# Row one-hots of a graph kernel built by forty comparisons with a per-partition number

## What was changed

The four comparisons of two broadcast tensors (each 128 x 1280 elements of 16 bits) become forty comparisons of the table `iota_16` (128 x 128, 16 bits) with one number per partition, a column of `slot_row`. That number is held in 32 bits, so `slot_row` changes its type. The last of each ten instructions raises `row_ready`.

```diff
-        slot_row = sb("slot_row", [P, HT], F16)
+        slot_row = sb("slot_row", [P, HT], F32)
...
             for q in range(DPIECES):
-                cols = slice(q * DSHARE, (q + 1) * DSHARE)
-                dve.tensor_tensor(row_hot[:, cols, :], iota_16[:, None, :].to_broadcast([P, DSHARE, P]),
-                                  slot_row[:, cols, None].to_broadcast([P, DSHARE, P]), ALU.is_equal).then_inc(row_ready, 1)
+                for t in range(q * DSHARE, (q + 1) * DSHARE):
+                    ins = dve.tensor_scalar(row_hot[:, t, :], iota_16[:, :], slot_row[:, t:t + 1], None, ALU.is_equal)
+                ins.then_inc(row_ready, 1)
```

## The computation

```python
deg  = segment_sum(ones, dst)                 # after one more loop is added to every node
norm = dinv[src] * dinv[dst]                  # dinv = rsqrt(deg)
x = x + relu(segment_sum((layernorm(x) @ W)[src] * norm[:, None], dst) + b)
x = x + (gelu((layernorm(x) @ U1) @ V1 + b1) @ U2) @ V2 + b2
```

## The kernel as it stood

| what | us |
| --- | --- |
| measured time, median of 3 (lowest to highest) | 1310.92 (1309.28 to 1310.95) |
| the profiled execution's own time; its span | 1308.98; 1307.1 |
| PE busy over the span | 1248.8 (96%) |
| DVE busy over the span | 1062.4 (81%) |
| ACT copy of `ps_q` (L509), the last that the U1 by V1 matmuls (L977) need from ACT: start, duration | 31.25, 1.02 |
| PE L983 (U2 by V2), 8 matmuls: start, duration | 41.11, 5.13 |
| DVE L741, start; its idle time before (released by ACT L525) | 49.45; 4.26 |
| DVE L783, start; start of the next DVE instruction (L786) | 57.20; 57.40 |
| DVE L798, start; start of the next DVE instruction (L799) | 59.60; 59.73 |
| ACT start of the first of three L503 casts (`w_hi`, k = 5, 6, 7); the three together | 32.46; 2.97 |

### One profiled run, no edit

One profiled execution on the slowest core, in us unless ns is written; L12 is line 12 of the kernel. 1 busy time (PEld: TensorE's weight loads), 2 busy tenths in 40 slices (PEclk: granted clock), 3 DMA queues, 4 the chain that ended last, 5 costly groups with the idle time before them and its releaser, 6 DMA issues. The chain is left out here.

```text
span 1307.1 us, 21601 instructions
## 1 busy us (share of the span) xinstructions
PE 1248.8 (96%) x6530; PEld 1056.5 (81%) x6530; DVE 1062.4 (81%) x2784; ACT 704.6 (54%) x888; POOL 772.4 (59%) x589
## 2 busy tenths in 40 slices
PE   4489999999999999999999999999999999999995
PEld 3368888888888888888888888888888888888883
DVE  8777888888888888888888888888888888888852
ACT  2336555555555555555555555555555555555542
POOL 6546666665666666556666665666666556666532
PEclk9689999999999999999999999999999999999996
DMA  6212222222222222222222222222222222222100
GB/s 233 76 43 68 95 76 80 83 97 83 80 97 82 81 79 95 88 80 81 96 78 82 90 97 80 82 90 84 79 81 98 90 83 81 98 80 82 52 33 34
DMA packets 39958, 109.96 MB, mean 84 GB/s; under 512 B 12428, under 2 KB 13516, under 8 KB 39926
## 3 DMA queue, kind: packets, MB, share of 16 engines
q1 hardware_dynamic: 26022, 89.03, 18.8%
q0 software_dynamic: 13904, 20.55, 5.3%
HBM read 89.48 MB, written 41.00 MB: 100 GB/s over the span
## 5 line engine op out<-in xcount | busy, mean ns | idle before, releaser
L1037 PE MATMUL ps_z<-w_lo,yt_hi 128*128 128x512 f32 x1264 | 508.3, 402 | 0.0
L1037 PE MATMUL ps_z<-w_hi,yt_hi 128*128 128x512 f32 x1264 | 504.6, 399 | 0.8 <-DVE yt_lo L852 0.7
L1037 PE MATMUL ps_z<-w_hi,yt_lo 128*128 128x512 f32 x1264 | 496.0, 392 | 0.0
L409 POOL TENSOR_TENSOR gn_r<-shared,in_tile 128x1024 fp32r<-128x1024 f32 x79 | 189.1, 2394 | 354.0 <-issue 273.9
L1037 PEld LDWEIGHTS ps_z<-w_hi,yt_hi 128*128 128x128 f32 x1264 | 238.0, 188 | 53.6 <-DVE yt_lo L852 1.5
L1037 PEld LDWEIGHTS ps_z<-w_hi,yt_lo 128*128 128x128 f32 x1264 | 238.8, 189 | 46.8
L1037 PEld LDWEIGHTS ps_z<-w_lo,yt_hi 128*128 128x128 f32 x1264 | 239.1, 189 | 39.8
L416 POOL TENSOR_TENSOR xt_r<-shared,xt_r 128x1024 fp32r<-128x1024 f32 x79 | 190.1, 2407 | 111.7 <-ACT shared L566 111.7
L831 DVE TENSOR_TENSOR shared<-ps_z,shared 128x512 f32<-128x512 f32 x158 | 109.3, 692 | 130.1 <-PE ps_z L1037 130.1
L424 POOL TENSOR_TENSOR shared<-shared 128x1024 f32<-128x1024 f32 x79 | 189.2, 2394 | 5.4 <-ACT shared L551 5.4
L557 ACT ACTIVATE shared<-shared,f_bi,f_sc 128x1024 f32<-128x1024 f32 x79 | 98.3, 1245 | 117.3 <-DVE f_bi L792 117.3
(11 more groups left out here) (177 smaller groups left out, 1781.7 us busy)
## 6 DMA issues: line engine op xcount, KB each, us to landing
shared<-in_x SPq DMA_DIRECT2D x78, 512.0 KB, 3.3
out<-shared SPq DMA_DIRECT2D x78, 512.0 KB, 2.6
shared<-in_L_gnn_W SPq DMA_DIRECT2D x8, 512.0 KB, 6.8
shared<-in_x,idx_src POOLq DMA_INDIRECT x79, 4.3
g_dinv<-dinv_dram,idx_dinv POOLq DMA_INDIRECT x79, 3.2
shared<-in_L_ffn_U SPq DMA_DIRECT2D x1, 1024.0 KB, 7.1
shared<-in_L_ffn_V SPq DMA_DIRECT2D x1, 1024.0 KB, 10.6
shared<-in_L_gnn_b SPq DMA_DIRECT2D x1, 512.0 KB, 4.2
```

The source lines that it names most:

```text
L409: pool.tensor_tensor(gn_r[:, :], gn_t, gn_hi_t.bitcast(F32), ALU.subtract).then_inc(gn_lo, 1)
L1037: mm = pe.matmul(ps_z[:, h * H2:(h + 1) * H2], y_part, w_part, start=(k == 0 and part == 0), stop=last)
```

## A guess before measuring

The prediction took TensorE to bound the main loop, so only its start mattered: 1310.9 us plus 5.6 us of prologue loss gave 1316.5 us, 8 times in 10 between 1310.5 and 1319.0 us.

## Timing with the edit

Slower: a run takes 0.65% more time than it did.

The changed kernel takes 1317.95 us (median of 4 runs, 1317.29 to 1318.48), the kernel before in the same comparison 1310.10 us (4 runs). The ratio is 1.0065 with a 95% interval of 1.0051 to 1.0078, so the change costs 7.9 us by the medians, 6.7 to 10.2 us by the interval.

What follows compares the result with a forecast made beforehand.

Steps and rivals of the forecast that it cites:

- The matmuls U1 by V1 follow the last one-hot piece: Prologue: U1 by V1 start at 34.25 us, right after the last one-hot piece is ready at 33.90 us.
- a shift of it moves the end one for one: Prologue: one chain follows the last piece, so its delay passes on in full; at most 2 us can be won.
- Forty comparisons start 0.16 us apart: VectorE, prologue: forty short comparisons take 6.4 us against 5.69 us for the four, a loss of 0.7 us by itself.
- GpSimd's copies slip through: GpSimd, prologue: gather starts near 29.5 us, not 35.35; subtractions fall among the comparisons near 31 and 33.5 us.
- The two subtractions hold VectorE for 4.7 us: Prologue: two GpSimd subtractions, 2.35 us each, hold comparisons until they end, adding 4.7 us.
- The gather may hold VectorE for a further 1 us: Prologue: GpSimd's gather may hold VectorE's comparisons a further 1 us.
- The integer operation behind the comparisons (L629): VectorE, prologue: L629, at 5.39 us for some 0.2 us of work, gets its 5 us back, off the chain.
- The main loop is not touched: Main loop: bound by TensorE and unchanged; only how much later or earlier it begins counts.
- the sum 1310.9 + 5.6 = 1316.5 us: Whole kernel: 1310.9 us before plus 5.6 us lost in the prologue gives the forecast 1316.5 us.
- larger term: Prologue: GpSimd's subtractions holding the forty comparisons, 4.7 us.
- the further 0.2 us: Prologue: the sum adds 5.6 us where comparisons and subtractions were stated as +5.4 us; the gather might add 1 us.

## Looking back

### Why the prediction was right, and the step of it that was wrong

**Main cause of the outcome.** The forty short comparisons of VectorE let two long subtractions of GpSimd start in their midst, and a subtraction under way holds the comparison that meets it until it ends: the comparisons took 11.86 us in place of 5.69, and 5.27 us of that are such holding. With the two subtractions alone made to wait for the comparisons these took 6.63 us, and the matmuls that wait for them (U1 by V1) started at 35.20 us, not 40.41. The changed kernel with its tiles left in their old place shows the price of the prologue as a whole: 6.2 us over before. The second cause is the growth of `slot_row` from 80 to 160 bytes, which moves the tiles behind it by 64 bytes; the kernel before with that shift alone took 1312.62 us against 1309.46 us, 3.2 us more. The ratios of the two kernels (1.0049 and 1.0024) make 1.0073 together; the change measured 1.0065 (1.0051 to 1.0078). The two causes are separated by these runs, but what in the chip makes the shift cost time is not known.

**Point by point.**

- *The matmuls U1 by V1 follow the last one-hot piece, and a shift of it moves the end one for one.* Right: the last piece came 6.16 us later, the matmuls 6.16 us, the VectorE work at the end of that chain 6.19 us. From there to the loop 0.6 us came back in this trace, since VectorE's pause ahead of its first work in the loop was 2.68 us in place of 3.30; in the traces of four kernels that share the prologue of before this pause ranges from 3.1 to 4.1 us, so that part of it is chance.
- *Forty comparisons start 0.16 us apart, 6.4 us in all, 0.7 us more than the four.* Right: 0.1625 us, 6.5 us; with all of GpSimd's work behind them they took 6.59 us, 0.9 us more than the four.
- *GpSimd's copies slip through, so the gather comes near 29.5 us and the subtractions near 31 and 33.5 us, into the comparisons.* Right: 0.18 us for the copy, the gather at 29.85, the subtractions at 31.09 and 33.44 us.
- *The two subtractions hold VectorE for 4.7 us.* Right in kind and slightly small: the comparison due at 30.32 us was already held, 0.8 us ahead of the first subtraction's start, so it came to 5.27 us. The Trainium skill, "SBUF — State Buffer", section "Who interferes with whom", describes a pair of ports of the on-chip memory (SBUF) that VectorE and GpSimd share and that one of them keeps for a whole instruction. It says there that this also meets a VectorE instruction with two inputs in that memory when GpSimd's one reads it. No trace shows the ports, but the holding agrees: in the kernel with forty comparisons of two tensors one start was followed by the next only after 3.22 us and another after 2.39 us, where 0.20 us is the rule.
- *The gather may hold VectorE for a further 1 us.* The further 0.8 us were there, while the gather was under way, but not by the gather alone: with the subtractions put off and the gather in place the row of comparisons lost 0.05 us.
- *The integer operation behind the comparisons (L629), which a subtraction had held, gets its 5 us back, off the chain.* Right: 5.39 us before, 0.20 us after, and the chain was no shorter for it.
- *The main loop is not touched; what counts is how much later or earlier it begins.* This step failed: the sum had no term for the loop. No instruction of the loop changed, but a tile takes 15.365 us in place of 15.318, 3.7 us over the kernel. The prediction gave no weight to the diff's first line, the 32-bit `slot_row`; it moved all later tiles by 64 bytes, and with that shift alone a tile takes 15.367 us.

So the sum 1310.9 + 5.6 = 1316.5 us had its larger term right and lacked 3 us or more for the loop. Its terms as written, 0.7 and 4.7 us, make 5.4; the further 0.2 us has no source of its own, and the gather's "further 1 us" is the only term left for it. That the sum came within 1.5 us of 1317.95 us is in part luck: it started from 1310.92 us, the median of three executions, while beside the other kernels the kernel before took 1309.0 to 1309.5 us in 12 to 16 executions each. That high start made up for about half of what the loop cost.

**What stays open.** Which of the moved tiles matters, and what in the chip makes fourteen matmuls slower, wasn't tried: of the tiles that the fourteen read only `spread` moved, and only two of them read it. Nor was it tried whether other instructions that touch a moved tile at that time slow them. A shift of 96 bytes costs 16 ns a tile and one of 64 bytes 47 ns, so it is not a matter of whether the tiles are moved but to where.

### What to carry to other kernels

Before a long VectorE instruction is cut into short ones, look at what GpSimd has waiting: here the long ones kept GpSimd out, and the short ones let it in, each time for as long as its instruction took. If the cut is wanted, put GpSimd's long instruction behind it by a semaphore; here that took the comparisons from 11.86 to 6.63 us, though the kernel stayed slower than before (1313.64 against 1309.0 us). And a change of one small tile's size is a change of the place of every tile declared after it: keep the others in place, or run the old kernel with the new places before the instructions are blamed.

### What the runs showed of the hardware that was not expected

- With a subtraction queued behind a gather, the hold begins ahead of the start that the profile gives to the subtraction. The comparison that started at 30.16 us never let the next one start until 33.42 us, though the subtraction starts at 31.09 us; in the kernel where no subtraction stood behind the same gather (29.86 to 31.06 us), the comparisons went on starting and lost 0.05 us in all. Two more kernels with a subtraction right behind the gather show it too: no comparison started after 30.17 us in one (subtraction at 31.09 us) and after 30.43 us in the other (31.21 us) until a subtraction was at its end. Whether the gather, the queued subtraction or both take that time wasn't separated further.
- A tiny instruction is held no less than a large one: an addition of two single numbers took 2.29 us beside a subtraction. Nor do the two engines take turns: between two subtractions VectorE got one comparison done in one execution (holds of 3.3 and 2.3 us) and none in another (5.56 us).
- A comparison of 128 x 128 elements of 16 bits in the form with a number per partition starts 0.1625 us after the one ahead of it, that of two tensors 0.202 us, and the long one of 128 x 1280 elements 1.40 us, 0.14 us for every 128 columns. Ten short ones of the first form are dearer than one long one by 0.22 us, counted without any holding.
- 64 bytes of shift of small tiles slow two matmuls on `spread` and the twelve behind them by some 48 ns in sum (the mean of one on `spread` goes from 390 to 395 ns) in each of 79 tiles. From the first matmul on `spread` on, the distances of the starts are 236, 229, 231 and 231 ns in the changed kernel, 236, 229, 231 and 230 ns in the kernel before with that shift, and 227, 227, 227 and 226 ns in the kernel before.
